# Quantised cross-attention softmax: scores made twice, once for the row maxima and once for the exponentials

## What was changed

The scores of a unit are made twice. One pass makes four products of 512 columns into three small buffers (sm_X) for the maxima alone, five units ahead; VectorE reduces each as it comes and makes the biases of four units together with three instructions. The other pass makes the same products again into two buffers of 1024 columns (sm_E), which ScalarE reads in two exponentials of 1024 columns. The rings of counts and transposed counts grow from three to four, and the value products come three units behind the exponentials and no longer two.

```diff
--- before.py
+++ after.py
@@ -1060,37 +1060,39 @@
     nc = c.nc
     st, sb, ps, sem = stage(nc, "sm")
     NU = H * TT
-    FEW = 512
-    MOST = T2 - FEW
-    VPT = 4
+    NQ = T2 // 512
+    HALF = T2 // 2
+    RING = 4
+    LEAD, LAG = 5, 3
+    GROUP = 4
+    XB = 3
     with st:
-        count = sb("count", [P, 3, T2], I16)
-        codeT = sb("codeT", [P, 3, CT, P], F16)
-        half = sb("half", [P, NU, 2])
+        count = sb("count", [P, RING, T2], I16)
+        codeT = sb("codeT", [P, RING, CT, P], F16)
+        part = sb("part", [P, NU, NQ])
+        top = sb("top", [P, NU])
         bias = sb("bias", [P, NU])
         qs = sb("qs", [P, NU])
         nqs = sb("nqs", [P, NU])
-        pM, pF = ps("M", [P, 2, MOST]), ps("F", [P, FEW])
+        pE, pX = ps("E", [P, 2, HALF]), ps("X", [P, XB, 512])
         pO = ps("O", [P, 512])
-        q_ok, m_ok, f_ok, m_max, f_max, factored, biased, em_ok, ef_ok, o_ok, o_out = (
-            sem(n) for n in ("q_ok", "m_ok", "f_ok", "m_max", "f_max", "factored", "biased", "em_ok", "ef_ok", "o_ok",
-                             "o_out"))
-        turned = [sem(f"turned{r}") for r in range(3)]
+        q_ok, x_ok, x_out, topped, factored, biased, e_ok, e_out, o_ok, o_out = (
+            sem(n) for n in ("q_ok", "x_ok", "x_out", "topped", "factored", "biased", "e_ok", "e_out", "o_ok", "o_out"))
+        turned = [sem(f"turned{r}") for r in range(RING)]
         block = st.enter_context(nc.Block())
 
         @block.sync
         def _(sp):
             for u in range(NU):
-                r = u % 3
-                sp.wait_ge(ef_ok, u + 1)
-                sp.wait_ge(em_ok, u + 1)
-                if u >= 3:
-                    sp.wait_ge(o_ok, u - 2)
+                r = u % RING
+                sp.wait_ge(e_out, 2 * u + 2)
+                if u >= RING:
+                    sp.wait_ge(o_ok, u - RING + 1)
                 sp.dma_start(codeT[:, r], count[:, r].bitcast(F16), transpose=True).then_inc(turned[r], 16)
                 h = (u + 1) // TT + KSLOTS - 1
                 if (u + 1) % TT == 0 and h < H:
-                    sp.wait_ge(m_ok, TT * (h - KSLOTS + 1))
-                    sp.wait_ge(f_ok, TT * (h - KSLOTS + 1))
+                    sp.wait_ge(e_ok, 2 * TT * (h - KSLOTS + 1))
+                    sp.wait_ge(x_ok, NQ * TT * (h - KSLOTS + 1))
                     sp.wait_ge(k_in, 48 * h)
                     load_head(sp, KS, KSd, k_in, h)
 
@@ -1098,47 +1100,49 @@
         def _(pe):
             pe.wait_ge(q_in, 48)
 
-            def keys(u, lo):
+            def scores(dst, u, lo):
                 at = u // TT % KSLOTS * T2 + lo
-                return KS[:, at:at + 512]
-
-            def most(u):
+                return nc.tensor.matmul(dst, QS[:, u * P:(u + 1) * P], KS[:, at:at + 512], start=True, stop=True)
+
+            def for_maximum(u, q):
                 if u < NU:
+                    n = u * NQ + q
                     pe.wait_ge(k_in, 48 * (u // TT) + 48)
-                    if u >= 2:
-                        pe.wait_ge(em_ok, u - 1)
-                    for q in range(MOST // 512):
-                        mm = nc.tensor.matmul(pM[:, u % 2, q * 512:(q + 1) * 512], QS[:, u * P:(u + 1) * P],
-                                              keys(u, FEW + q * 512), start=True, stop=True)
-                    mm.then_inc(m_ok, 1)
-
-            def few(u):
+                    if n >= XB:
+                        pe.wait_ge(x_out, n - XB + 1)
+                    scores(pX[:, n % XB, :], u, q * 512).then_inc(x_ok, 1)
+
+            def for_exponential(u, half):
                 if u < NU:
                     if u >= 1:
-                        pe.wait_ge(ef_ok, u)
-                    nc.tensor.matmul(pF[:], QS[:, u * P:(u + 1) * P], keys(u, 0), start=True, stop=True).then_inc(f_ok, 1)
+                        pe.wait_ge(e_out, 2 * u - 1 + half)
+                    scores(pE[:, half, 0:512], u, half * HALF)
+                    scores(pE[:, half, 512:HALF], u, half * HALF + 512).then_inc(e_ok, 1)
 
             def values(u, lo, hi):
                 if 0 <= u < NU:
                     h, t = u // TT, u % TT
                     if lo == 0:
-                        pe.wait_ge(turned[u % 3], u // 3 * 16 + 16)
+                        pe.wait_ge(turned[u % RING], u // RING * 16 + 16)
                         if t == 0 and h >= 1:
                             pe.wait_ge(o_out, h)
                     for k in range(lo, hi):
-                        mm = nc.tensor.matmul(pO[:, t * HD:(t + 1) * HD], codeT[:, u % 3, k, :],
+                        mm = nc.tensor.matmul(pO[:, t * HD:(t + 1) * HD], codeT[:, u % RING, k, :],
                                               VC[:, k, h * HD:(h + 1) * HD], start=(k == 0), stop=(k == CT - 1))
                     if hi == CT:
                         mm.then_inc(o_ok, 1)
 
-            most(0)
-            few(0)
-            most(1)
-            for u in range(NU + 2):
-                few(u + 1)
-                values(u - 2, 0, CT // 2)
-                most(u + 2)
-                values(u - 2, CT // 2, CT)
+            for u in range(LEAD):
+                for q in range(NQ):
+                    for_maximum(u, q)
+            for half in range(2):
+                for_exponential(0, half)
+            for u in range(NU + LAG):
+                for half in range(2):
+                    for_exponential(u + 1, half)
+                    for_maximum(u + LEAD, 2 * half)
+                    values(u - LAG, half * (CT // 2), (half + 1) * (CT // 2))
+                    for_maximum(u + LEAD, 2 * half + 1)
 
         @block.vector
         def _(dve):
@@ -1148,37 +1152,23 @@
             nc.vector.tensor_scalar(nqs[:], qs[:], -1.0, None, ALU.mult).then_inc(q_ok, 1)
             dve.wait_ge(q_ok, 2)
 
-            def most_max(u):
-                if u < NU:
-                    dve.wait_ge(m_ok, u + 1)
-                    nc.vector.tensor_reduce(half[:, u, 0:1], pM[:, u % 2, :], AX.X, ALU.max).then_inc(m_max, 1)
-
-            def row_bias(u):
-                if u < NU:
-                    dve.wait_ge(f_ok, u + 1)
-                    nc.vector.tensor_reduce(half[:, u, 1:2], pF[:], AX.X, ALU.max).then_inc(f_max, 1)
-                    b = bias[:, u:u + 1]
-                    dve.wait_ge(m_max, u + 1)
-                    dve.wait_ge(f_max, u + 1)
-                    nc.vector.tensor_scalar(b, half[:, u, 0:1], half[:, u, 1:2], nqs[:, u:u + 1],
-                                            ALU.max, ALU.mult).then_inc(factored, 1)
-                    dve.wait_ge(factored, u + 1)
-                    nc.vector.tensor_scalar(b, b, math.log(255.0), None, ALU.add).then_inc(biased, 1)
-
-            most_max(0)
-            row_bias(0)
-            most_max(1)
             for u in range(NU):
-                row_bias(u + 1)
-                most_max(u + 2)
+                for q in range(NQ):
+                    n = u * NQ + q
+                    dve.wait_ge(x_ok, n + 1)
+                    nc.vector.tensor_reduce(part[:, u, q:q + 1], pX[:, n % XB, :], AX.X, ALU.max).then_inc(x_out, 1)
+                if u % GROUP == GROUP - 1:
+                    g = slice(u - GROUP + 1, u + 1)
+                    dve.wait_ge(x_out, (u + 1) * NQ)
+                    nc.vector.tensor_reduce(top[:, g], part[:, g, :], AX.X, ALU.max).then_inc(topped, 1)
+                    dve.wait_ge(topped, u // GROUP + 1)
+                    nc.vector.tensor_tensor(bias[:, g], top[:, g], nqs[:, g], ALU.mult).then_inc(factored, 1)
+                    dve.wait_ge(factored, u // GROUP + 1)
+                    nc.vector.tensor_scalar(bias[:, g], bias[:, g], math.log(255.0), None, ALU.add).then_inc(biased, 1)
 
         @block.scalar
         def _(act):
             act.wait_ge(q_ok, 2)
-
-            def exponential(u, src, part, n, done):
-                nc.scalar.activation(count[:, u % 3, part], src, ACT.Exp, bias=bias[:, u:u + 1],
-                                     scale=qs[:, u:u + 1], accum_out=esum[:, n, u:u + 1]).then_inc(done, 1)
 
             def take_products(h):
                 act.wait_ge(o_ok, (h + 1) * TT)
@@ -1186,13 +1176,16 @@
                                      scale=2.0 ** 24).then_inc(o_out, 1)
 
             for u in range(NU):
-                act.wait_ge(biased, u + 1)
-                if u >= 3:
-                    act.wait_ge(turned[u % 3], u // 3 * 16)
-                exponential(u, pF[:], slice(0, FEW), 1, ef_ok)
-                if u % TT == 2 and u > TT:
-                    take_products(u // TT - 1)
-                exponential(u, pM[:, u % 2, :], slice(FEW, T2), 0, em_ok)
+                act.wait_ge(biased, u // GROUP + 1)
+                if u >= RING:
+                    act.wait_ge(turned[u % RING], u // RING * 16)
+                for half in range(2):
+                    act.wait_ge(e_ok, 2 * u + half + 1)
```

(5 more changed lines are left out.)

## The computation

```python
def _fq_unsigned(x, axis):
    s = jnp.max(x, axis=axis, keepdims=True) / 255.0
    s = jnp.maximum(s, 1e-08)
    q = jnp.clip(jnp.round(x / s), 0.0, 255.0) * s
    return x + jax.lax.stop_gradient(q - x)
...
attn = jnp.einsum('bhqd,bhkd->bhqk', q, k)
attn = jax.nn.softmax(attn.astype(jnp.float32), axis=-1)
attn = _fq_unsigned(attn, axis=-1)
out = jnp.einsum('bhqk,bhkd->bhqd', attn, v)
```

## Baseline

| | before |
|---|---|
| median of 3 runs | 2165.83 us (2165.19 to 2174.73) |
| profiled execution, its own time | 2166.47 us |
| its span in the trace | 2164.8 us |
| mean granted TensorE clock over the span | 0.819 |
| TensorE, VectorE, ScalarE busy, whole span | 78%, 63%, 52% |
| softmax stage, first to last score product | 447.9 to 903.7 us |
| TensorE, VectorE, ScalarE busy in 460 to 480, of 20 us | 13.30, 15.25, 14.56 us |
| granted clock in every stretch read between 440 and 920 us | 0.50 |
| idle of ScalarE on the biases, 460 to 900 us | 128.7 us in 111 waits |

### Its profile

How to read it: one execution, slowest core, us unless ns; L and a number is a source line. 1 busy time by engine, 2 the same in 40 slices (tenths; PEclk the granted TensorE clock), 3 DMA queues, 4 the chain that set the end, 5 groups by cost and what they waited for, 6 DMA issues and landing times. The chain is left out here.

```text
span 2164.8 us, 26912 instructions
## 1 busy us (share of the span) xinstructions
PE 1692.0 (78%) x9206; PEld 854.5 (39%) x9206; DVE 1371.9 (63%) x2668; ACT 1124.4 (52%) x1870; POOL 257.7 (12%) x223
## 2 busy tenths in 40 slices
PE   8987588646666666582766468999999769998998
PEld 4543233313333333251322234544555324684443
DVE  2656588857777777654654557788887554335545
ACT  1775577446776767520544346766677432124411
POOL 0120034400000000023000323122220100001000
PEclk9988799855555555585998679999999989999999
DMA  8377768479899998836685536656564330010001
GB/s 316 137 258 257 264 229 308 127 137 160 160 161 162 162 167 160 151 108 228 154 183 120 129 98 144 120 115 136 101 146 90 67 137 1 20 59 0 1 1 39
DMA packets 542694, 298.32 MB, mean 138 GB/s; under 512 B 465889, under 2 KB 491361, under 8 KB 537825
## 3 DMA queue, kind: packets, MB, share of 16 engines
q1 hardware_dynamic: 537056, 277.65, 52.8%
q0 software_dynamic: 5504, 18.94, 3.0%
HBM read 136.72 MB, written 45.90 MB: 84 GB/s over the span
## 5 line engine op out<-in xcount | busy, mean ns | idle before, releaser
L1154 DVE TENSOR_REDUCE sm_half<-sm_M 128x1 f32<-128x1536 f32 x128 | 224.9, 1757 | 84.7 <-PE sm_M L1111 84.6
L1111 PE MATMUL sm_M<-room 96*128 96x512 bf16 x384 | 184.2, 617 | 119.0 <-ACT sm_count L1180 91.0
L1180 ACT ACTIVATE sm_count<-sm_M,sm_bias,sm_qs 128x1536 int16<-128x1536 f32 x128 | 207.6, 1622 | 0.0
L1180 ACT ACTIVATE sm_count<-sm_F,sm_bias,sm_qs 128x512 int16<-128x512 f32 x128 | 99.5, 777 | 132.7 <-DVE sm_bias L1166 131.2
L1771 PE MATMUL ca_bank<-ca_WH,ca_XH 128*128 128x512 bf16 x384 | 146.9, 383 | 12.1 <-DVE ca_G L1940 12.1
L1129 PEld LDWEIGHTS sm_O<-room,sm_codeT 128*128 128x128 f16 x2048 | 106.8, 112 | 110.7 <-issue 101.0
L1771 PE MATMUL ca_bank<-ca_WL,ca_XH 128*128 128x512 bf16 x384 | 146.7, 382 | 0.0
L1771 PE MATMUL ca_bank<-ca_WH,ca_XL 128*128 128x512 bf16 x384 | 146.7, 382 | 0.0
L1892 ACT ACTIVATE ca_e<-ca_bank,ca_bia,ca_rq 128x128 f32<-128x128 f32 (+3 forms) x128 | 78.7, 615 | 115.2 <-DVE ca_bia L1954 114.7
L1119 PE MATMUL sm_F<-room 96*128 96x512 bf16 x128 | 76.6, 599 | 60.3 <-ACT sm_count L1180 60.3
L2507 PE MATMUL ff_bank<-lx_fw_X,lx_fw_W 128*128 128x512 f16 x512 | 112.9, 384 | 0.0
(11 more groups left out here) (388 smaller groups left out, 3582.0 us busy)
## 6 DMA issues: line engine op xcount, KB each, us to landing
ternary<-room SPq DMA_DIRECT2D x24, 1024.0 KB, 5.0
room<-in_l0f_g SPq DMA_DIRECT2D x8, 2048.0 KB, 10.1
room<-in_l0f_u SPq DMA_DIRECT2D x8, 2048.0 KB, 10.0
room<-in_l0f_d SPq DMA_DIRECT2D x8, 2048.0 KB, 10.8
fx_TW<-ternary SPq DMA_DIRECT2D x4, 3072.0 KB, 10.5
fx_TW<-ternary POOLq DMA_DIRECT2D x24, 512.0 KB, 4.8
room<-key_parts SPq DMA_DIRECT2D x48, 128.0 KB, 3.0
slot_out<-ex_out SPq DMA_DIRECT2D x23, 256.0 KB, 2.3
```

The source lines that it names most:

```text
L1111: mm = nc.tensor.matmul(pM[:, u % 2, q * 512:(q + 1) * 512], QS[:, u * P:(u + 1) * P], keys(u, FEW + q * 512), start=True, stop=True)
L1154: nc.vector.tensor_reduce(half[:, u, 0:1], pM[:, u % 2, :], AX.X, ALU.max).then_inc(m_max, 1)
L1180: nc.scalar.activation(count[:, u % 3, part], src, ACT.Exp, bias=bias[:, u:u + 1], scale=qs[:, u:u + 1], accum_out=esum[:, n, u:u + 1]).th ...
```

## Expected

The prediction took the DMA queue as the floor, 3.25 us a unit instead of 3.56: 40 us won, less about 8 us at the start and some for the clock, left about 25 us, so 2140 us, range 2085 to 2220.

## Timing with the edit

The kernel now needs 3.5% less time.

| | before | after |
|---|---|---|
| median of 4 runs | 2167.7 us (2165.19 to 2174.73) | 2094.24 us (2085.67 to 2095.85) |
| ratio, 95% interval | | 0.9648 [0.9612, 0.9684] |
| profiled execution, its own time and span | 2166.47, 2164.8 us | 2095.85, 2094.1 us |
| first score to last value product | 447.9 to 913.3 us | 454.1 to 840.3 us |
| a unit, from exponential to exponential | 3.56 us | 2.85 us |

The kernel is 3.5% faster. The stage of the change became 79.2 us shorter (465.4 to 386.2 us). The profiled span fell by 70.7 us: here the stage began 6.2 us later, and what follows it took 2.3 us longer (1251.5 and 1253.8 us).

A forecast was written before the change was run, and what follows sets the result against it.

The forecast's parts named there:

- The removal of the loop: Softmax stage: maxima five units ahead in own buffers break the wait loop; a unit, 3.56 us before, costs its busiest engine's time.
- The clock: TensorE in the softmax stage: saturated at half clock, it should be granted more, run mostly fast and stay off the path.
- The way to a slower kernel: Softmax stage: clock stays low or falls repeatedly, TensorE sets 4.35 us a unit, kernel about 2268 us.
- The floor of the DMA: Softmax stage: queue of transposes and keys, 3.18 us a unit, can't be removed and bounds a unit at 3.25 us.
- The sum: Whole kernel: 40 us won over 128 units, less about 8 us at the start and some for the clock, leaves 25 us.
- The start: Start of the softmax stage: the first exponential waits for four units' maxima, about 8 us more.
- The other engines' terms: Softmax stage, per unit: VectorE about 2.9 us with grouped biases, ScalarE 2.6 us for two exponentials.
- The prediction's alternative of 2085 us: Softmax stage: if DMA time per unit shrinks when transfers queue, VectorE's 2.9 us a unit sets the pace, giving 2085 us.

The follow-up runs named there:

- The old schedule with a busier TensorE: The kernel before with eight extra products of 256 columns a unit on TensorE, results unread, no score buffer or wait changed: 2150.34 us, ratio 0.9906.

## Review

### Why the prediction had the direction right and the gain too small

**The main cause.** The time fell because scores for the maxima now lie in buffers of their own, so that ScalarE no longer waits for a bias that waits for scores that wait for ScalarE. A unit fell from 3.56 to 2.85 us, and ScalarE's wait for biases between 480 and 790 us fell from 90.9 to 17.4 us. The old schedule with a busier TensorE, clock 0.92 in place of 0.50, still took 3.45 us a unit and 2150.34 us; with the deeper rings and later value products as well, 3.29 us and 2138.61 us. The new schedule with only two units of lead and a bias for each unit alone took 2089.61 us, as fast as the change at 2094.24 us. So clock and rings give 29 us of the 73. The old loop's size fits: in the trace of the kernel before, one turn of it (large score products, maxima, exponentials, the next products) took 7.07 us for two units, 3.53 each; with 0.81 us for the large products, as in the run with the busier TensorE, in place of 1.44, it would be 3.22, an estimate beside the 3.29 measured. What stands between 2138.61 and 2089.61 us is the second scores in their own buffers, with the exponentials cut in equal halves that go with them; the halves weren't tried alone. The long lead and the grouped biases are worth 0.12 us a unit (2.97 to 2.85), 15 us in all, and give 7 of them back at the start, where the first exponential waits for four units' maxima (14.5 against 7.3 us after the first score).

**The removal of the loop: right.** The prediction said that the loop would go and a unit would then cost what its busiest resource needs. It does.

**The clock: right, on thin support.** The prediction took TensorE as mostly fast once it was saturated, and pointed to a stretch that was 62% busy at 0.92. The softmax stage before was 66% busy (26.55 of 40 us) at 0.50, so that stretch could not decide it; the old schedule with the busier TensorE, at 0.92, bears the forecast out. After the change TensorE was granted 0.50 for the first 22 us of the stage and 0.94 from 480 to 800 us. At half clock the new schedule paced ScalarE at 1.64 to 1.77 us a half unit, even without value products, at full clock at 1.18 to 1.20 us. The way to a slower kernel that the prediction named, 4.35 us a unit at half clock, was thus a real one, but the half clock lasted for those 22 us and for short falls later, as from 733 to 739 us.

**The floor of the DMA: the term that was mis-sized.** The prediction read a queue share of 89.7% as an engine that is 90% full, made 3.18 us a unit of it, and took 3.25 us as the floor. It was right that the transposes would become the floor, and wrong on its height, 2.85 us. With the transposes left out after the first four units a unit took 2.56 us; with half of each maximum left out, VectorE at 195.88 of 320 us, it stayed at 2.86; with five buffers in place of four and the value products a unit later, 2.86 too. The share sums the time of all packets and is no occupancy with a ceiling of one: under the change it reads 1.16. It can only pass one if packets that are under way at once are counted side by side; so 0.90 left room, and how much could not be read from it. Counted from the packets of the traces, at least one was under way in 260 of the 310 us from 480 to 790 before and in all 310 after. In two us of the kernel after the share is at 1.46 and only 49 GB/s move (the last two columns):

```profile
733.00:735.00 2.00, 0.99 (x3) 0.09 (x1) 1.14 (x2) 0.36 (x2) 0.00 (x0) 0.50 1.46 49
```

SyncE in order of time in the kernel after (start, length, count) shows the floor from the issuing side:

```profile
611.33 20.55 SPq L1091 DMA_TRANSPOSE sm_codeT<-sm_count  x8
631.98 1.76 SPq L1054 DMA_DIRECT2D room<-key_parts  x3
633.85 21.78 SPq L1091 DMA_TRANSPOSE sm_codeT<-sm_count  x8
```

Eight transposes and three loads of keys fill 22.5 us (611.33 to 633.85), 2.8 us a unit, with hardly a gap: the single issues add up to 21.6 us. Twelve such groups in a row, from 517.84 to 794.98 us, take 2.89 us a unit. All 112 transposes from the 9th to the 120th unit were ready, their second exponential done, before SyncE began to issue them, by 2.6 us in the median; in the kernel before, only 13 of them had to queue for more than 0.2 us. This shows the floor at work in the change itself. Whether the issue is slow by itself or is held back by the DMA engines wasn't tried; single issues took from 1.3 us, and their median rose from 1.9 us before to 2.4. The Trainium skill, page "DMA: Bandwidth & Descriptors", section "Latency and other measured facts", gives 261 GB/s for DMA transposes in one kernel whose middle dimension was not contiguous; for 524 KB a unit that would be an estimate of 2.0 us. This trace comes out slower: 200 GB/s with the keys in the saturated stretch, and 2.85 us a unit.

**The sum.** The prediction had 128 x (3.56 - 3.25), 40 us, less 8 us of later start and some for the clock: 25 us. Measured: 127 x (3.56 - 2.85) is 90 us less, the first exponential comes 8.7 us later behind the first score (14.5 against 5.8), the end costs 1.6 us more (8.5 against 6.9 us from the last exponential to the last value product), and 79 us are left in the stage. The start was sized well. The other engines' terms were a little high: VectorE 2.56 us a unit and not 2.9, ScalarE 1.19 us a half unit and not 1.3. The prediction's alternative of 2085 us, in which the DMA time of a unit shrinks when transfers queue, came close to the measured time, but by luck: the packets' time did not shrink (114.0% of 350 us over 122 units is 3.27 us a unit, where the prediction had 3.18), packets ran side by side, and the limit was the transposes and not VectorE.

**Open.** The stage began at 454.1 us in the profiled execution of the change and at 446.9 and 448.6 us in variants whose program is the same up to there. What moves the start by 7 us wasn't pursued.

### What to carry to other kernels

Where an engine needs a reduction over the same data that it then consumes, and both read one buffer, making the data a second time in buffers of its own can be cheaper than waiting, if the producer has room at the clock that it will then be granted. Look for the loop in the waits (each engine waiting for the next) and price a unit by the slowest single resource once the loop is gone. Don't read a DMA share as the part of the time that is taken: take the transfers out and see how far the pace falls, and look whether transfers stand ready before they are issued.

### What the runs showed of the hardware that was not expected

- The busy share of the DMA engines goes above one: 1.16 over 320 us, with 200 GB/s, where the kernel before had 0.91 with 162 GB/s over its 400 us from 480.
- Of the transposes that SyncE began to issue between 480 and 800 us of the kernel after, 19 had a packet of the instruction queue (q8) begin after their issue and before their landing. They landed 3.95 us after their issue had ended, in the median, and the other 92 took 2.29 us. That the one causes the other wasn't tried.
- Maxima of 512 columns that follow each other cost less than their recorded length: in the kernel without the transposes 512 of them were 681 ns each in the record and 309.2 us busy in all, 604 ns a piece.
- TensorE stayed at half clock through the whole stage before, busy in 267.50 of 400 us, and held 0.92 in the same schedule with the extra products, busy in 309.26 of 400 us.
